# Layernorm, two adjacency mixes and an int8 FFN on one core: who scales the FFN sums, who makes the normalized rows, and when GpSimd adds the residual

### Which function is being tuned?

```python
def gnn(h, adj):                       # h: (64, 128, 512), adj: (128, 128)
    z_l, z_g, v = h @ W_lang.T, h @ W_grav.T, h @ W_V.T
    zn  = z_l / max(norm(z_l), 1e-8)
    A_l = max(zn @ zn.T, 0) * not_eye
    d2  = max(sq + sq.T - 2 * z_g @ z_g.T, 0)          # sq = sum(z_g * z_g)
    A_g = exp(-d2 / (2 * sigma**2)) * not_eye
    K   = w_l * row_stochastic(A_l * adj) + (1 - w_l) * row_stochastic(A_g * adj)
    return (K @ v) @ W_O.T
def ffn(lhs):                          # int8 quantized product, per-row and per-column scales
    q_l = clip(round(lhs / lhs_scale), -127, 127)
    q_r = clip(round(rhs / rhs_scale), -127, 127)
    return (q_l @ q_r) * lhs_scale * rhs_scale
x1  = x  + gnn(layernorm(x), adj)
out = x1 + ffn(layernorm(x1))
```

### What does the change do?

- The FFN sums of tile t are multiplied by row scale and rhs_scale in one VectorE instruction at the end of the step, where ScalarE wrote the row-scaled sums before. The last tile but one keeps ScalarE for the row scale and GpSimd for rhs_scale.
- GpSimd only adds x1, and its list waits for kmat of the next tile (k_ready) before it does so.
- ScalarE makes the rows h as x * rstd1 + shift1, after the last v copy and before the half Gram copies; VectorE computes only shift1 = -mean * rstd1. Before, VectorE made h in two pairs, one ahead of the language edges.
- The statistics of the first layernorm stood at the head of the VectorE step, ahead of the norms; now they stand behind the y chunks, around x1_rows.
- The centered rows have a buffer of their own (cen) in place of y.

```diff
@@ -117,7 +118,9 @@
         def q_scale_of(t):
             return q_scales[:, 1 if isinstance(t, int) and t == LAST else 0]
 
-        cen_of = y_of
+        def cen_of(t, g):
+            return y_of(t, g) if isinstance(t, int) and t == LAST else cen[:, g, :]
+
         gm = sb("gm", [P, G, N])
         e_raw = sb("e_raw", [P, G, N])
         ae = sb("ae", [P, 2 * G, N])
@@ -561,6 +569,11 @@
                 hi_part(wv_hi[:, e, :], raw_v[:, e, :]).then_inc(wv_hi_out, 1)
             for j in range(C):
                 m_out("mg", mg_hi, j)
+            act.wait_ge(rstd1_ready, 1)
+            act.wait_ge(shift1_ready, 1)
+            for g in range(G):
+                nc.scalar.activation(h[:, g, :], tile_x(0, g), ACT.Identity, scale=rstd1[:, g:g + 1],
+                                     bias=shift1[:, g:g + 1]).then_inc(h_ready, 1)
             for k in range(C - 1):
                 wvo_out(k)
             for k in range(C):
@@ -596,8 +609,6 @@
 
             def center(t, half):
                 act.wait_ge(neg_mean_ready, 2 * t + half + 1)
-                if half == 0 and not (isinstance(t, int) and t in (0, LAST)):
-                    act.wait_ge(stored, 16 * t)
                 for g in (2 * half, 2 * half + 1):
                     nc.scalar.activation(cen_of(t, g), x1_of(t)[:, g, :], ACT.Identity, bias=neg_mean[:, g:g + 1]).then_inc(cen_ready, 1)
 
@@ -608,9 +619,18 @@
                                          bias=magic[:]).then_inc(qround_ready, 1)
 
             def ffn_rows(t, half):
+                if half == 0:
+                    act.wait_ge(stored, 16 * t)
                 for g in (2 * half, 2 * half + 1):
                     act.wait_ge(ffn_done, G * t + g + 1)
                     nc.scalar.activation(y[:, g, :], bank("ffn", g)[:], ACT.Copy, scale=q_scale_of(t)[:, g:g + 1]).then_inc(ffn_out, 1)
+
+            def h_rows(t, gs):
+                act.wait_ge(rstd1_ready, t + 1)
+                act.wait_ge(shift1_ready, t + 1)
+                for g in gs:
+                    nc.scalar.activation(h[:, g, :], tile_x(t, g), ACT.Identity, scale=rstd1[:, g:g + 1],
+                                         bias=shift1[:, g:g + 1]).then_inc(h_ready, 1)
 
             def y_and_k(i):
                 prev = not (isinstance(i, int) and i == 0)
@@ -642,14 +662,12 @@
                     q_round(t, 1)
                 v_out(i, 2)
                 v_out(i, 3)
+                h_rows(i + 1, range(G))
                 half_gram_copy(i, 0)
                 half_gram_copy(i, 1)
                 for k in range(C):
                     act.wait_ge(hT_done, C * (i + 1) + k + 1)
                     hi_part(hT_hi[:, k, :], bank("hT", k)[:]).then_inc(hT_hi_out, 1)
-                if prev:
-                    ffn_rows(t, 0)
-                    ffn_rows(t, 1)
 
             steps(act, body)
 
@@ -696,20 +714,15 @@
                 dve.wait_ge(mv_sem, G * t + g0 + 2)
                 nc.vector.tensor_scalar(ve[:, g0:g0 + 2], mv[:, g0:g0 + 2, 1], LN_EPS, None, ALU.add).then_inc(ve_sem, 1)
 
-            def tile_x(t, g):
-                return xr[:, bass.ds(t % XRING, 1), g].rearrange("p a d -> p (a d)")
-
             def ln1_stats(t, half):
                 if half == 0:
                     dve.wait_ge(x_loaded, 16 * (t + 1))
                 ln_stats(lambda g: tile_x(t, g), st1, mv1, ve1, (st1_ready, mv1_ready, ve1_ready), t, half)
 
-            def ln1_rows(t, gs):
+            def ln1_shift(t):
 
                 dve.wait_ge(rstd1_ready, t + 1)
-                for g in gs:
-                    nc.vector.tensor_scalar(h[:, g, :], tile_x(t, g), mv1[:, g, 0:1], rstd1[:, g:g + 1],
-                                            ALU.subtract, ALU.mult).then_inc(h_ready, 1)
+                nc.vector.scalar_tensor_tensor(shift1[:], mv1[:, :, 0], -1.0, rstd1[:], ALU.mult, ALU.mult).then_inc(shift1_ready, 1)
 
             def rhs_scales():
 
@@ -779,7 +792,7 @@
             ln1_stats(0, 1)
             for j in range(C):
                 m_lo_rows("mg", mg_lo, mg_hi, j)
-            ln1_rows(0, range(G))
+            ln1_shift(0)
             for k in range(C - 1):
                 wvo_lo_chunk(k)
             for k in range(C):
@@ -895,16 +908,24 @@
                 dve.wait_ge(v_hi_out, G * t + g + 1)
                 lo_part(v_lo[:, g, :], bank("v", g)[:], v_hi[:, g, :]).then_inc(v_lo_out, 1)
 
+            def ffn_rows(t):
+                if not (isinstance(t, int) and t == 0):
+                    dve.wait_ge(stored, 16 * t)
+                for g in range(G):
+                    dve.wait_ge(ffn_done, G * t + g + 1)
+                    nc.vector.scalar_tensor_tensor(y[:, g, :], bank("ffn", g)[:], q_scale_of(t)[:, g:g + 1], rhs_scale[:],
+                                                   ALU.mult, ALU.mult).then_inc(ffn_out, 1)
+
             def body(i):
                 prev = not (isinstance(i, int) and i == 0)
                 t = i - 1
 
-                if not (isinstance(i, int) and i == 1):
-                    ln1_stats(i + 1, 0)
-                    ln1_stats(i + 1, 1)
                 if prev:
                     norms(t)
-                ln1_rows(i + 1, (0, 1))
+                else:
+                    ln1_stats(1, 0)
+                    ln1_stats(1, 1)
+                    ln1_shift(1)
                 y_lo_chunk(i, "yl", 0)
                 if prev:
                     language_edges(t)
@@ -920,13 +941,17 @@
                 y_lo_chunk(i, "yg", 1)
                 if prev:
                     kT_lo_part(t)
-                    ln1_rows(i + 1, (2, 3))
                     y_lo_chunk(i, "yg", 2)
                     y_lo_chunk(i, "yg", 3)
+                    if not (isinstance(i, int) and i == 1):
+                        ln1_stats(i + 1, 0)
                     x1_rows(t, 0)
                     x1_rows(t, 1)
+                    if not (isinstance(i, int) and i == 1):
+                        ln1_stats(i + 1, 1)
                     scales(t, 0)
                     v_lo_rows(i, 0)
+                    ln1_shift(i + 1)
                     scales(t, 1)
                     v_lo_rows(i, 1)
                     q_rows(t, 0)
@@ -954,6 +978,8 @@
                 if prev:
                     qT_rows(t, 1)
                 hT_lo_chunk(i + 1, C - 1)
+                if prev:
+                    ffn_rows(t)
 
             steps(dve, body)
 
@@ -1024,11 +1050,16 @@
             rstd1_rows(0)
 
             def y_rows(t):
-
+                pool.wait_ge(k_ready, t + 2)
+                for g in range(G):
+                    pool.wait_ge(ffn_out, G * t + g + 1)
+                    nc.gpsimd.tensor_tensor(y[:, g, :], y[:, g, :], x1[:, g, :], ALU.add).then_inc(y_ready, 1)
+
+            def last_y_rows(t):
                 for g in range(G):
                     pool.wait_ge(ffn_out, G * t + g + 1)
                     nc.gpsimd.tensor_tensor(y[:, g, :], y[:, g, :], rhs_scale[:], ALU.mult).then_inc(ffn_scaled, 1)
-                    pool.wait_ge(ffn_scaled, G * t + g + 1)
+                    pool.wait_ge(ffn_scaled, g + 1)
                     nc.gpsimd.tensor_tensor(y[:, g, :], y[:, g, :], x1[:, g, :], ALU.add).then_inc(y_ready, 1)
 
             def inverse_norms(t):
@@ -1042,14 +1073,18 @@
 
             def body(i):
                 prev = not (isinstance(i, int) and i == 0)
-                rstd1_rows(i + 1)
                 if prev:
                     inverse_norms(i - 1)
-                    if not (isinstance(i, int) and i == 1):
+                    if isinstance(i, int) and i == 1:
+                        rstd1_rows(2)
+                    else:
                         y_rows(i - 2)
                     rstd2_rows(i - 1, 0)
                     rstd2_rows(i - 1, 1)
+                    if not isinstance(i, int):
+                        rstd1_rows(i + 1)
                 else:
+                    rstd1_rows(1)
                     pool.wait_ge(rhs_steps, 1)
                     nc.gpsimd.partition_all_reduce(rhs_amax_all, rhs_amax, P, RMAX).then_inc(rhs_all, 1)
 
@@ -1062,7 +1097,7 @@
             inverse_norms(LAST)
             rstd2_rows(LAST, 0)
             rstd2_rows(LAST, 1)
-            y_rows(LAST - 1)
+            last_y_rows(LAST - 1)
             for g in range(0, G, 2):
                 pool.wait_ge(ffn_out, G * LAST + g + 1)
                 nc.gpsimd.tensor_tensor(y_of(LAST, g), y_of(LAST, g), x1_of(LAST)[:, g, :], ALU.add).then_inc(y_ready, 1)
```

More of the change, by code:

```diff
@@ L109, in adj_gnn_ffn_kernel @@
         y = sb("y", [P, G, D])
+        cen = sb("cen", [P, G, D])
         def x1_of(t):
@@ L130, in adj_gnn_ffn_kernel @@
         rstd1, rstd2 = sb("rstd1", [P, G]), sb("rstd2", [P, G])
+        shift1 = sb("shift1", [P, G])
         sq = sb("sq", [P, 2 * G])
@@ L185, in adj_gnn_ffn_kernel @@
         st1_ready, mv1_ready, ve1_ready, rstd1_ready, h_ready = (sem(n) for n in ("st1_ready", "mv1_ready", "ve1_ready", "rstd1_ready", "h_ready"))
+        shift1_ready = sem("shift1_ready")
```

(2 more changed lines are left out.)

### What does the profiler show before the change?

How to read it: one execution, slowest core, us unless ns; L and a number is a source line. 1 busy time by engine, 2 the same in 40 slices (tenths; PEclk the granted TensorE clock), 3 DMA queues, 4 the chain that set the end, 5 groups by cost and what they waited for, 6 DMA issues and landing times.

```text
span 813.4 us, 12386 instructions
## 1 busy us (share of the span) xinstructions
PE 731.3 (90%) x3928; PEld 596.2 (73%) x3928; DVE 692.5 (85%) x1857; ACT 340.1 (42%) x593; POOL 217.5 (27%) x194
## 2 busy tenths in 40 slices
PE   7999997979979797997979899797988979799973
PEld 6878886868768686886868678686867868687751
DVE  4899979798897979979797997979799797978897
ACT  4423442534434353443535444253444425344351
POOL 0011024060421506033050603305060230605115
PEclk9999999999999999999999999999999999999997
DMA  7210101111020110202011020111102011100102
GB/s 261 104 53 1 53 1 52 52 52 52 0 103 0 52 52 25 78 0 78 25 52 52 0 103 0 55 48 52 52 0 103 0 52 52 52 0 1 53 0 104
DMA packets 20081, 39.08 MB, mean 48 GB/s; under 512 B 992, under 2 KB 1120, under 8 KB 20064
## 3 DMA queue, kind: packets, MB, share of 16 engines
q1 hardware_dynamic: 20064, 38.87, 13.6%
HBM read 22.09 MB, written 16.78 MB: 48 GB/s over the span
## 4 chain that ended last, share of the span: by engine, by line
PE 54%; DVE 36%; issue 7%; ACT 1%; DVEq 1%; DMA 1%; SPq 0%; POOL 0%
PE ring L306 35%; PE gram L402 11%; DVE ae L824 7%; DVE st L691 4%; DVE hT_lo L679 3%; DVE y_lo L679 3%; DVE ae L840 2%; DVE ae L801 2%; DVE deg L831 2%; PE ring L437 2%; PE ring L333 2%; DVE coef L838 2%; DVE ae L818 1%; PE ring L354 1%; DVE kmat L842 1%
## 5 line engine op out<-in xcount | busy, mean ns | idle before, releaser
L529 ACT ACTIVATE y_hi<-ring 128x512 fp32r<-128x512 f32 x130 | 77.8, 600 | 162.3 <-PE ring L306 159.4
L306 PE MATMUL ring<-wvo_hi,hT_lo 128*128 128x512 f32 x256 | 101.9, 398 | 0.0
L306 PE MATMUL ring<-wvo_hi,hT_hi 128*128 128x512 f32 x256 | 100.9, 394 | 0.9 <-DVE y_lo L679 0.9
L306 PE MATMUL ring<-wvo_lo,hT_hi 128*128 128x512 f32 x256 | 101.1, 395 | 0.0
L1022 POOL TENSOR_TENSOR rstd<-ve,minus_half 128x4 f32<-128x4 f32 x16 | 16.2, 1012 | 313.3 <-DVE ve L697 313.3
L679 DVE TENSOR_TENSOR y_lo<-ring,y_hi 128x512 fp32r<-128x512 f32 x130 | 84.5, 682 | 7.9 <-ACT y_hi L529 7.7
L1041 POOL TENSOR_TENSOR rstd<-ve,minus_half 128x2 f32<-128x2 f32 x32 | 22.4, 701 | 222.2 <-DVE ve L697 222.2
L1032 POOL TENSOR_TENSOR y<-y,x 128x512 f32<-128x512 f32 x60 | 80.0, 1333 | 4.7
L1030 POOL TENSOR_TENSOR y<-y,rhs_scale 128x512 f32<-128x512 f32 x60 | 79.4, 1323 | 0.0
L402 PE MATMUL gram<-y_lo,hT_hi 128*128 128x256 f32 x256 | 72.3, 283 | 0.0
L402 PE MATMUL gram<-y_hi,hT_hi 128*128 128x256 f32 x256 | 72.3, 283 | 0.0
(11 more groups left out here) (150 smaller groups left out, 1779.4 us busy)
## 6 DMA issues: line engine op xcount, KB each, us to landing
xr<-in_x_dram SPq DMA_DIRECT2D x16, 1024.0 KB, 5.3
out_dram<-y SPq DMA_DIRECT2D x15, 1024.0 KB, 4.3
xr<-in_L_gnn_W_lang_dram SPq DMA_DIRECT2D x4, 256.0 KB, 5.6
y<-in_L_gnn_W_O_dram SPq DMA_DIRECT2D x1, 1024.0 KB, 8.1
xr<-in_L_gnn_W_grav_dram SPq DMA_DIRECT2D x1, 1024.0 KB, 10.3
x<-in_L_gnn_W_V_dram SPq DMA_DIRECT2D x1, 1024.0 KB, 13.7
y<-in_L_ffn_rhs_dram SPq DMA_DIRECT2D x1, 1024.0 KB, 8.3
out_dram<-xr SPq DMA_DIRECT2D x4, 256.0 KB, 2.1
```

The lines of the kernel that those rows point to most:

```text
L306: mm = nc.tensor.matmul(dst, lhs(a, k), rhs(b, k), start=(n == 0), stop=(n == last))
L529: return nc.scalar.activation(dst, src, ACT.Copy)
```

### How long did it take before?

| what | value |
|---|---|
| time, median of 3 runs | 815.51 us |
| span of the profiled execution | 813.4 us |
| TensorE busy | 731.3 us (90%) |
| VectorE busy | 692.5 us (85%) |
| ScalarE busy | 340.1 us (42%) |
| GpSimd busy | 217.5 us (27%) |
| TensorE idle before the transpose of kmat (L437), in all | 58.3 us, ended by VectorE's kmat (L842) |
| GpSimd y times rhs_scale (L1030), 60 of 128x512 | 79.4 us, 1323 ns each |
| GpSimd y plus x1 (L1032), 60 of 128x512 | 80.0 us, 1333 ns each |
| ScalarE centering (L602), 60 of 128x512 | 40.1 us, 716 ns each |

### What happened to the run time?

The edit saved 7.3% of the run time.

The changed kernel takes 756.4 us (median of 4 runs, 755.92 to 756.78) against 815.21 us (814.52 to 815.89): a ratio of 0.9274, 95% interval 0.9263 to 0.9285, that is 7.3% less. The prediction of 757 us, range 738 to 778, holds it.

What follows compares the result with a forecast made beforehand. TensorE was taken to set the pace, except for a wait for kmat once a step. Over 15 steps, 815.5 us less 15 x 5.8 plus 15 x 1.9 gave 757 us, range 738 to 778.

Steps and rivals of the forecast that it cites:

- Removed from TensorE: At TensorE's wait for kmat: 4.27 us of waiting and 1.5 us lost to slow clock, 5.8 us a step, would vanish.
- Given back at h: At the step's end: transposes of h wait 1 to 2 us, hi copies come behind half Gram copies; 1.9 us a step.
- How much shorter the chain to kmat gets: VectorE's chain to kmat: loses 3.3, 2, 3.4 and 2 us, gains 2.7 us of FFN passes; some 8 us less.
- The way to the other side: h late behind the moved statistics: TensorE waits 6 us, then runs slowly, about 820 us; slower had chance 0.04.
- the costlier case inside the range: At the transposes of h: the wait for h brings TensorE's slow clock back, still within 738 to 778 us.

### Why was the prediction right?

**The main cause is GpSimd's eight passes over y beside VectorE's edges.** The edges are VectorE's 128x128 operations that make the weights from which kmat is built. The passes made the edges with both operands in SBUF, and small operations behind them, wait on the way to kmat (1104 ns an edge, 286 after the change), and TensorE waited for kmat. Holding the same eight passes back until kmat is made, with VectorE's work left as it was, takes the kernel from 815.6 to 737.5 us. With the first statistics and h moved as in the change but the eight passes left in place it takes 814.8 us; with one wait more, which holds those eight passes back until kmat, 757.6. From the language edges to the end of kmat VectorE took 10.1 us before (410.67 to 420.81) and 5.2 us after (426.85 to 432.06).

**Removed from TensorE: right.** The forecast was 4.27 us of waiting a step and an estimated 1.5 us of low clock behind it. The wait summed to 58.3 us in 14 steps and is gone, and TensorE's busy time fell by 22 us, in the middle of the kernel from 43.58 to 42.19 us a step. That makes some 80 us, and the kernel with GpSimd alone held back gained 78, against the 87 us (15 x 5.8) of this term.

**Given back at h: right in kind, too large.** The forecast was 1.9 us a step, 28.5 in all, because four h rows on ScalarE come behind the last v copies and the moved statistics delay those. The trace shows 1.43 us, 13 times, 18.7 us in all. It put the end of the v copies about 1 us ahead of the end of the Grams: they end at 411.77, 0.9 us before the transposes of q, which follow the Grams, and the h rows at 414.58. Of two kernels that both hold GpSimd's eight passes back until kmat, the one with the statistics and h moved as in the change takes 757.6 us, with 20.6 us of waits for h, and the one without takes 737.5. With the statistics alone back at the head of the step the wait for h is gone, but one of 2.00 us for the inverse norms stands in its place, and the time is 766.0 us.

**The sum is closer than its terms.** The step forecast was 47.85 - 5.8 + 1.9 = 43.95 us and measured 43.67. Over the kernel the first term was some 7 us too large and the second 10, in part because both were counted 15 times where the waits come 14 and 13 times. These two errors offset one another to 3 us, and other idle time of TensorE makes up the rest. That the direction and the size came out is the mechanism's merit; that 757 lies within 1 us of 756.4 is luck.

**How much shorter the chain to kmat gets: wrong in its parts.** The prediction put it at "some 8 us": 5.3 us of edges and small operations no longer held, 5.4 us of statistics and h rows taken from ahead of kmat, less 2.7 us of FFN passes. Counted from the transposes of h to the end of kmat it fell from 23.6 to 17.35 us, 6.3 us. With GpSimd alone held back it is 17.3 us as well: the 5.3 us and 1.0 us more, which the prediction had missed, for two h rows ahead of the edges (1.96 us beside a pass over y, 1.00 without). With the statistics and h moved too, and no FFN passes on VectorE, it is 17.3 us again. So the moves of VectorE's work shortened nothing there beyond what GpSimd's did. With GpSimd's passes left beside the edges they brought 1.5 us (22.1 in place of 23.6), because VectorE then waited: 1.91 us for the transposed Grams and 1.09 us for the first y chunk, both paced by TensorE. Work that stands in such a gap is free, and taking it away frees nothing. The error did not reach the time, since 6.3 us is also more than the wait of 4.27 us.

**Not seen: the change gives 19 us away.** The kernel with only GpSimd held back (one wait in its list, a buffer of its own for the centered rows, and the wait for the store of y moved with it) takes 737.5 us; the statistics and h on ScalarE cost 20 us of that gain. With GpSimd behind kmat, moving the FFN scale to VectorE makes no difference clear of the noise (757.6 us without it, 756.4 with it). Nor does the wait for kmat once the scale is moved: with the four additions that are left not held back, the kernel took 756.6 us. So in the changed kernel either of the two would do.

**The way to the other side did not come.** It was a wait of 6 us for h with the low clock behind it. It was 1.43 us, and the granted clock of the steps stayed at 1.00, so the costlier case inside the range did not come either.

### What carries over to other kernels?

When one VectorE group takes several times as long as another of the same size, and it reads SBUF where the other reads PSUM, lay GpSimd's timeline beside it. If the ends coincide, move GpSimd's passes behind the result that TensorE waits for before moving anything else: here one wait, with a buffer of its own for the centered rows, did 78 us with no work taken off any engine. And before counting an instruction ahead of a late result as gain, look whether VectorE would wait in its place; only work behind the last such wait shortens the chain.

### What did the runs show of the hardware that was not expected?

- Operations on 4 or 8 columns can be held for as long as large ones. wr (128x4) takes 220 ns free and 1232 ns beside GpSimd, deg (128x8) 166 and 1111 to 1136 ns, coef 167 and 871 to 885 ns. Between deg and coef stands the reciprocal of the same 8 columns, with one operand: it takes 203 ns beside the passes and without them.
- What reads PSUM is not held: the language edges take 278 ns beside GpSimd and 287 without, y_lo 682 and 687 ns. Nor is a statistics pass, which has one operand in SBUF: two took 1.29 us beside GpSimd's passes where GpSimd alone was held back, and 1.29 us elsewhere. But one large operand is no safe sign: the h rows (tensor_scalar, one 128x512 operand in SBUF) take 1.00 us for two away from GpSimd's passes and 1.96 and 3.10 us beside them.
- The length of TensorE's wait alone does not tell whether the clock falls behind it. All 13 waits of 4.27 us in the kernel before were followed by slow 128x512 products (0.63 us and more, where 0.40 is usual), and each of its steps shows a granted clock of 0.96. With the wait down to 2.7 us, 8 of 14 were followed by slow products and 6 were not (the 4.54 us behind two of them show a granted clock of 0.62 and of 1.00). Of 13 waits of 2.00 us for the inverse norms one was (0.58 in the 4.02 us behind it). Behind the 13 of 1.43 us for h none was. With the 2.7 us waits a step lasts 46.7 to 47.0 us where the products stay fast and 47.9 to 48.9 us where they are slow, and this kernel's ten runs spread from 811.0 to 818.2 us.
